# Graph layer and mixture of experts on one core: the rows of the last two expert tiles added by one-hot products

**Profiler page.** One profiled execution on the slowest core, in us unless ns is written; L12 is line 12 of the kernel. 1 busy time (PEld: TensorE's weight loads), 2 busy tenths in 40 slices (PEclk: granted clock), 3 DMA queues, 4 the chain that ended last, 5 costly groups with the idle time before them and its releaser, 6 DMA issues. The chain is left out here.

```text
span 207.7 us, 4451 instructions
## 1 busy us (share of the span) xinstructions
PE 186.9 (90%) x1376; PEld 161.5 (78%) x1376; DVE 146.8 (71%) x520; ACT 106.1 (51%) x250; POOL 107.6 (52%) x149
## 2 busy tenths in 40 slices
PE   6999999999999999999999999899999999997000
PEld 6999877777779999999998777788888888886000
DVE  1779999889608799989786787566666666664055
ACT  2297989899511354433112554466666666664000
POOL 5443224333302375865883877666666666666300
PEclk9999999999999999999999999999999999999755
DMA  5999999999909919561111622553332222000098
GB/s 207 357 423 418 325 387 393 401 406 269 92 7 318 356 61 280 154 215 42 38 40 40 145 40 64 147 125 83 88 88 73 78 71 73 33 14 5 4 342 260
DMA packets 30475, 36.14 MB, mean 174 GB/s; under 512 B 4696, under 2 KB 27362, under 8 KB 28404
## 3 DMA queue, kind: packets, MB, share of 16 engines
q1 hardware_dynamic: 27632, 31.54, 47.8%
q0 software_dynamic: 2528, 4.24, 6.1%
q10 hardware_dynamic: 292, 0.07, 0.2%
HBM read 29.42 MB, written 7.40 MB: 177 GB/s over the span
## 5 line engine op out<-in xcount | busy, mean ns | idle before, releaser
L588 POOL DMA_INDIRECT y_tokens<-a_rows x47 | 46.2, 982 | 22.7 <-issue 21.3
L576 POOL DMA_INDIRECT x_sorted<-a_rows,slot x32 | 32.5, 1016 | 16.9 <-issue 8.8
L732 PE MATMUL two_banks<-support,adjT 128*128 128x128 f32 x320 | 40.0, 278 | 0.0
L732 PEld LDWEIGHTS two_banks<-support,adjT 128*128 128x128 f32 x320 | 37.3, 192 | 0.0
L961 ACT COPY adjT<-two_banks 128x1024 f32<-128x1024 f32 x32 | 30.9, 1020 | 8.6 <-PE two_banks L668 8.6
L668 PEld LDWEIGHTS two_banks<-ident,a_rows 128*128 128x128 f32 x256 | 28.7, 141 | 6.1 <-issue 6.0
L668 PE MATMUL two_banks<-ident,a_rows 128*128 128x128 f32 x256 | 30.6, 273 | 0.0
L1154 DVE TENSOR_REDUCE row_sum<-a_rows 128x1 f32<-128x2048 f32 (+1 forms) x15 | 26.4, 1780 | 0.0
L1054 ACT COPY a_rows<-bank 128x256 f32<-128x256 f32 x47 | 17.6, 374 | 16.8 <-PE bank L823 15.7
L1402 DVE TENSOR_TENSOR xgT<-two_banks,xgT 128x128 fp32r<-128x128 f32 x47 | 13.6, 290 | 6.9 <-ACT xgT L1046 2.2
L823 PE MATMUL bank<-ident,a_rows 128*128 128x128 f32 x94 | 18.0, 273 | 0.0
(11 more groups left out here) (162 smaller groups left out, 357.2 us busy)
## 6 DMA issues: line engine op xcount, KB each, us to landing
a_rows<-in_adj SPq DMA_DIRECT2D x16, 1024.0 KB, 7.0
a_rows<-x_sorted SPq DMA_DIRECT2D x47, 65.0 KB, 1.9
w_raw<-in_L_ffn_w SPq DMA_DIRECT2D x6, 384.0 KB, 5.2
w_raw<-in_L_ffn_w SPq DMA_DIRECT2D x2, 768.0 KB, 5.4
adjT<-y_tokens SPq DMA_DIRECT2D x3, 512.0 KB, 4.8
x_sorted<-pad SPq DMA_DIRECT2D x17, 65.0 KB, 7.0
x_mid<-in_x SPq DMA_DIRECT2D x4, 256.0 KB, 6.2
w_raw<-in_L_ffn_w SPq DMA_DIRECT2D x2, 512.0 KB, 4.2
```

The source lines that it names most:

```text
L576: nc.gpsimd.indirect_dma_start(x_sorted, bass.IndirectOffsetOnAxis(ap=slot[:, u, k, t:t + 1], axis=0), rows[:, u, t, k, :], None).then_inc ...
L588: nc.gpsimd.indirect_dma_start(y_tokens, bass.IndirectOffsetOnAxis(ap=xg[:, t % XRING, D + 1:ROW].bitcast(U32), axis=0), y_out[:, t % YRIN ...
L732: mm = nc.tensor.matmul(acc_bank(g)[:, t * D:(t + 1) * D], blocks[:, first + t, j, :], scaled[:, j, :], start=j == 0, stop=j == NT - 1)
```

**Old kernel.**

| | before |
|---|---|
| median of 3 executions | 209.93 us (209.01 to 210.56) |
| profiled execution | 209.51 us, span 207.7 us |
| TensorE busy | 186.9 us (90%) |
| VectorE busy | 146.8 us (71%) |
| GpSimd busy | 107.6 us (52%) |
| ScalarE busy | 106.1 us (51%) |
| mean granted TensorE clock | 0.97 of full speed |

**Reference program.**

```python
N, D, E, HID = 2048, 128, 16, 256                    # float32 throughout
x = x + gnn(layernorm(x), adj, W, b)                 # D^-1/2 (adj + I) D^-1/2 @ (x @ W.T + b)
h = layernorm(x)
probs = softmax(h @ gate_w + gate_b)
top_probs, top_idx = top_k(probs, 2)                 # two experts for each token
top_probs = top_probs / top_probs.sum(-1)
y_e = (silu(h @ w1[e]) * (h @ w2[e])) @ w3[e]        # for each expert e
x = x + sum over the token's two experts of top_prob * y_e
```

**Patch.** Only the first 45 tiles (`SENT`) are sent by GpSimd. `y_tokens` is cleared by four DMAs behind the loads of the expert weights, so the slots that the last two tiles would have filled hold zero. SyncE loads the destination slots of these two tiles again; VectorE turns them into token numbers (`find_tokens`) and, in the loop from tile 18 on, makes one-hot matrices of 128 x 128 for each of the two tiles and 16 token blocks, in 16 operations of 128 x 256 (`match_tokens`). Behind the last tile TensorE multiplies each with the tile's scaled rows, 32 fp32 products of 128 x 128 x 128 into four PSUM banks, and VectorE adds these to `x_mid` (`add_placed`), beside the sums from the reloaded `y_tokens`.

```diff
+    LAST = 2
+    SENT = NTILE - LAST
...
+        is_at = GROUP[NG - 3][0] * N
+        is_here = adjT[:, is_at:is_at + LAST * NT * P].rearrange("p (l i n) -> p l i n", l=LAST, i=NT)
...
+        def placed_bank(q):
+            if q < 3:
+                return bank[(0, 1, 4)[q]]
+            return bank[6][:, (q - 3) * 2 * D:(q - 2) * 2 * D]
...
 (SyncE, behind the loads of the expert weights)
+            y_rows = y_tokens.rearrange("(p r) d -> p r d", p=P)
+            for r in range(0, SLOTS // P, XG * TOPK):
+                sp.dma_start(y_rows[:, r:r + XG * TOPK], pad[:, 0:D].unsqueeze(1).to_broadcast([P, XG * TOPK, D])
+                             ).then_inc(y_cleared, 16)
...
+                if t == XRING:
+                    last_row_of = Entries(sp, 0, 1, NULL_ROW, "last")
+                    last_row_of.load(FIRST[SENT])
+                    for n in range(LAST):
+                        sp.dma_start(last_dest[:, n, :], x_sorted[bass.ds(last_row_of.values[SENT + n], P), D:ROW]
+                                     ).then_inc(last_loaded, 16)
...
             for u in range(YRING):
-                sp.wait_ge(y_sent[u], 16 * len(range(u, NTILE, YRING)))
+                sp.wait_ge(y_sent[u], 16 * len(range(u, SENT, YRING)))
...
 (GpSimd)
-            for t in range(NTILE):
+            pool.wait_ge(y_cleared, 16 * (SLOTS // P // (XG * TOPK)))
+            for t in range(SENT):
                 send_y(t)
...
 (TensorE, behind the last expert step)
+            pe.wait_ge(matched, LAST * NT // 2)
+            pe.wait_ge(y_ready, NTILE)
+            for q, part in enumerate(PART):
+                for i in range(part.start, part.stop):
+                    to = placed_bank(q)[:, (i - part.start) * D:(i - part.start + 1) * D]
+                    for n in range(LAST):
+                        mm = nc.tensor.matmul(to, is_here[:, n, i, :], y_out[:, (SENT + n) % YRING, :],
+                                              start=n == 0, stop=n == LAST - 1)
+                mm.then_inc(placed, 1)
...
 (VectorE)
+            def find_tokens():
+
+                dve.wait_ge(last_loaded, 16 * LAST)
+                dve.wait_ge(numbers_ready, 2)
+                nc.vector.tensor_scalar(last_token[:], last_dest[:, :, 1].bitcast(I32), 1, None, ALU.arith_shift_right).then_inc(last_step, 1)
+                dve.wait_ge(last_step, 1)
+                nc.vector.tensor_copy(last_token_f[:], last_token[:]).then_inc(last_step, 1)
+                dve.wait_ge(last_step, 2)
+                nc.vector.tensor_tensor(in_block[:], block_base[:].unsqueeze(1).to_broadcast([P, LAST, NT]),
+                                        last_token_f[:].unsqueeze(2).to_broadcast([P, LAST, NT]), ALU.add).then_inc(last_step, 1)
+
+            def match_tokens(m):
+
+                n, i = m % LAST, m // LAST * 2
+                dve.wait_ge(last_step, 3)
+                nc.vector.tensor_tensor(is_here[:, n, i:i + 2, :], column_no[:].unsqueeze(1).to_broadcast([P, 2, P]),
+                                        in_block[:, n, i:i + 2].unsqueeze(2).to_broadcast([P, 2, P]),
+                                        ALU.is_equal).then_inc(matched, 1)
...
+            MATCH_AT = {XRING + 2 + m * 27 // (LAST * NT // 2): m for m in range(LAST * NT // 2)}
             for t in range(3, NTILE):
                 gated(t)
+                if t == XRING:
+                    find_tokens()
+                if t in MATCH_AT:
+                    match_tokens(MATCH_AT[t])
                 if t + 4 < NTILE:
                     tile_rest(t + 4)
                 if t + 3 < NTILE:
                     hidden(t + 3)
 
+            def add_placed(q):
+
+                part = PART[q]
+                dve.wait_ge(placed, q + 1 if q < 3 else len(PART))
+                nc.vector.tensor_tensor(x_mid[:, part, :], x_mid[:, part, :],
+                                        placed_bank(q).rearrange("p (i d) -> p i d", d=D), ALU.add).then_inc(base_ready, 1)
+
+            add_placed(0)
             for q, part in enumerate(PART):
+                if q + 1 < len(PART):
+                    add_placed(q + 1)
                 dve.wait_ge(z_loaded[q], 16)
                 nc.vector.tensor_tensor(z_buf[:, part, 0, :], z_buf[:, part, 0, :], z_buf[:, part, 1, :],
                                         ALU.add).then_inc(z_sum, 1)
                 dve.wait_ge(z_sum, q + 1)
+                dve.wait_ge(base_ready, q + 1)
                 nc.vector.tensor_tensor(x_mid[:, part, :], x_mid[:, part, :], z_buf[:, part, 0, :],
                                         ALU.add).then_inc(out_ready, 1)
```

More of the change, by code:

```diff
@@ L141, in graph_moe @@
         pad = sb("pad", [P, ROW])
+        column_no = sb("column_no", [P, P])
+        block_base = sb("block_base", [P, NT])
+        last_dest = sb("last_dest", [P, LAST, 2])
+        last_token = sb("last_token", [P, LAST], I32)
+        last_token_f = sb("last_token_f", [P, LAST])
+        in_block = sb("in_block", [P, LAST, NT])
         xgT = sb("xgT", [P, 2, 2, P], F32R)
@@ L201, in graph_moe @@
         z_buf = adjT[:, z_at:z_at + NT * TOPK * D].rearrange("p (i k d) -> p i k d", k=TOPK, d=D)
+        is_at = GROUP[NG - 3][0] * N
+        is_here = adjT[:, is_at:is_at + LAST * NT * P].rearrange("p (l i n) -> p l i n", l=LAST, i=NT)
+        assert z_at + NT * TOPK * D <= is_at and is_at + LAST * NT * P <= NT * N and SENT in FIRST
         W_STAGE, e = [], 0
@@ L305, in graph_moe @@
         y_psum = sem("y_psum")
+        y_cleared = sem("y_cleared")
+        numbers_ready = sem("numbers_ready")
+        last_loaded = sem("last_loaded")
+        last_step = sem("last_step")
+        matched = sem("matched")
+        placed = sem("placed")
+        base_ready = sem("base_ready")
         y_ready = sem("y_ready")
@@ L333, in graph_moe, with __init__ @@
         class Entries:
-            def __init__(self, eng, column, sets, most):
+            def __init__(self, eng, column, sets, most, name="entry"):
                 self.eng, self.column, self.most = eng, column, most
-                self.regs = [[eng.alloc_register(f"{eng.engine}_entry{i}_{j}") for j in range(BATCH)] for i in range(sets)]
+                self.regs = [[eng.alloc_register(f"{eng.engine}_{name}{i}_{j}") for j in range(BATCH)] for i in range(sets)]
                 self.values = {}
@@ L590, in send_y @@
                     y_out[:, t % YRING, :], None, bounds_check=SLOTS - 1, oob_is_err=False).then_inc(y_sent[t % YRING], 16)
+            nc.gpsimd.iota(column_no[:], pattern=[[1, P]], base=0, channel_multiplier=0, **exact).then_inc(numbers_ready, 1)
+            nc.gpsimd.iota(block_base[:], pattern=[[-P, NT]], base=0, channel_multiplier=0, **exact).then_inc(numbers_ready, 1)
             group_root(0)
```

**Outcome.** New time over old: 1.0081, so slower.

The changed kernel takes 210.87 us (median of 20 executions, 208.31 to 212.75), the kernel before 209.06 us in the same comparison. The ratio is 1.0081, with a 95% interval of 1.0060 to 1.0103: 0.8% slower. The ratio leaves out four slow executions of the changed kernel, over 1.5% above its fastest, the profiled one among them; the median counts them.

The account below looks back on a forecast made before the run. The prediction took TensorE to pace the expert part at 1.48 us a tile, then a serial end chain. A 0.6 us gain there, less 0.3 us loop slip, with free clears, gave 209.6 us, range 208.0 to 211.8.

Parts of the forecast that it names:

- the clears run where the page shows the DMA engines at two tenths or less, and cost nothing: Behind the expert weight loads: the four clears of y_tokens fall where DMA share is two tenths or less, costing 0 us.
- The gain at the end: Behind the last tile: two sends fewer land the reload 2.77 us sooner; products and additions leave a 0.6 us gain.
- The matches in the loop: Expert tile loop: 16 VectorE matches of about 0.42 us each, partly fitting idle time, cost 0.3 us of slip.
- The way to a slower kernel: Kernel end: TensorE does the products at half clock, 16 us in place of 8, near 217 us in all.

**Why the prediction was wrong.**

The prediction gave 209.6 us, about 0.3 us faster than before. Measured were 210.87 us against 209.06 us, 0.8% slower. The time lies within the range that was given, but on the other side of the kernel before.

**The main cause.** The four clears of `y_tokens`, 2 MB, follow the last weight loads and keep the DMA engines full to almost 100 us (a share of 1.07 from 94 to 100 us, against 0.12 before), while GpSimd scatters the tokens' rows to `x_sorted`. A scatter then lands 4.8 us behind its issue (median) in place of 2.5 us. A small copy of ScalarE that waits for a scatter, now for 3.25 us in place of 1.22 us, holds up the work behind it in ScalarE's order, and TensorE stands idle for 1.77 us in the stage that must end before the first expert tile can be loaded. That load comes 2.34 us later, counted from the first weight load. Added alone to the kernel before, the clears made it 1.38% slower (0.70 to 2.05%), from 208.71 to 211.16 us. Without them the change took 207.92 us, ratio to before 0.9977 (0.9932 to 1.0023). Moved ahead of the weight loads, they cost nothing that could be measured (207.86 us, ratio 0.9972, 0.9935 to 1.0009). And left where they are, with this copy and the next one like it put behind the work that they held up, they cost nothing either, though scatters still took 5.0 us (207.89 us against 208.89 us, ratio 0.9962, 0.9911 to 1.0014). With only the first of the two copies moved, the second one stopped ScalarE for 5.71 us, and the kernel took 210.93 us.

**The step that failed: the clears run where the page shows the DMA engines at two tenths or less, and cost nothing.** The share was nearly read rightly: the page shows five and six tenths up to 93.5 us, while the last weights land, and one tenth behind that, where most of the clears' bytes moved. But it says how much room there is, and not who waits for the little that runs. What ran in those slices were the scatters, and the next steps of ScalarE waited for their landing: before the change one of these copies had already waited 1.22 us, and the next one 3.21 us. The scatters had room to spare in bandwidth and little in time. And with the clears the share did not stay low: 1.07 of the engines' time between 94 and 100 us, against 0.12 before. That the scatters shared the engines with 2 MB of other writes was not weighed at all, though the trace of the kernel before had a price for it: four scatters that ran beside weight loads landed 4.0 to 4.7 us behind their issue, in a place where no engine waited for them.

The Trainium skill's page "DMA: Bandwidth & Descriptors" (section "Queues, rings and completion order") says that each DMA engine goes round between the queues that have work, a packet at a time. The trace agrees as far as it goes: the scatters, on GpSimd's queue, were not held until the clears ended, but took twice their time (4.8 us in place of 2.5 us). The Trainium skill's page "TensorE: Matmul & The Clock Gate" (section "Architectural detail: the array is 16× 32×32, not 1× 128×128") says that ScalarE works through its queue strictly in order. The two kernels with copies moved agree: one wait of 5.71 us on ScalarE held up everything behind it, and the order alone brought the time back.

**The gain at the end: right in kind, too small.** Two sends fewer and products in their place were to gain 0.6 us. From the start of the last scaling to the end of VectorE's last sum it was 11.87 us in place of 13.02 us: 1.15 us. The other traces agree: 11.86 to 11.89 us in four more with the products, 13.19 us in one more without. The products took 7.39 us and not 8.0 us. The reload was issued 0.77 us behind the start of the last scaling in place of 3.38 us, and the first of the old sums began at 4.95 us in place of 7.34 us, 2.39 us sooner (2.77 us were forecast for the reload). From there to the end it took 6.92 us in place of 5.68 us, since three of the five new additions still stand in it: 1.24 us given back, as the prediction argued, and only the size was off.

**The matches in the loop.** 0.3 us of slip were forecast for the 16 matches. From the first tile load to the last scaling it was 79.17 us, against 79.47 us before: none is seen. But over all traces it was 79.17 to 80.43 us with the matches and 79.47 and 79.70 us without, so a slip of 0.3 us is neither shown nor excluded. In a tile with a match the operation of 0.42 us fitted into VectorE's idle time, of which 0.26 us were left.

**The way to a slower kernel** that was named, products at half clock at the end, did not come: they ran at a granted clock of 1.00, 0.115 us an instruction. The clock did fall, but at 98.8 us, behind the idle time that the clears had caused. How much of the loss is the clock's is not separated: in the kernel before with only the clears added TensorE was idle for 2.42 us, the clock stayed at 1.00, and the first tile load was late by as much (54.10 us behind the first weight load, 54.16 us with the change, 51.82 us before).

**What stays open.** Between the two traces the sum is 2.34 us lost ahead of the tiles, 0.30 us gained in the loop and 1.15 us at the end: 0.9 us. (The spans differ by 2.2 us, but 1.29 us of that stand ahead of the first weight load, where the other traces show no delay.) The interval of the measured ratio is 1.3 to 2.2 us. These are single executions that vary by about as much (the loop alone by 1.3 us), and no run separates it. Nor is it shown that the change without the loss is faster than the kernel before: the ratios of the three kernels that avoid it, 0.9977, 0.9972 and 0.9962, all have intervals that include 1.

**What to carry to other kernels.**

A stretch with idle DMA engines is free for a bulk transfer only if nobody waits for the small transfers in it: look for the waits on their landing before putting one there. When a DMA is made slower, follow each wait for it into its engine's order and see what stands behind it; a small operation that waits early for a buffer can be put behind work that needs nothing from it. And when one such wait is moved away, look for the next of the same kind before judging the cause by the time.

**What the runs showed of the hardware.**

TensorE's granted clock fell to 0.50 at about 98.8 us, behind 1.77 us of idle time that had ended at 97.9 us, and stayed there until about 102.2 us with TensorE busy throughout. With one copy of ScalarE moved, the clock fell to 0.50 as well, at about 101.8 us, behind 1.55 us of idle time that had ended at 101.1 us. In the kernel before with only the clears added, 2.42 us of idle time in the same place brought no fall. So the length of one pause did not tell here whether the clock falls.

Writing 2 MB from a small constant in SBUF, in rows of 512 bytes, moved about 350 GB/s between 96 and 99 us, with the scatters beside it, and kept the DMA engines' busy share at 1.1. The weight loads of the kernel before did the same from 88 to 90 us (364 GB/s, a share of 1.11): a clear of this kind crowds the engines as a large load does.
